# One-hots of destinations for the products of an edge layer: ScalarE from broadcast rows in place of TensorE transposes

### What does this kernel compute?

```python
x_e   = concatenate([h[src], h[dst], e], axis=1)        # 64 + 64 + 1 per edge
m     = relu(x_e @ W1 + b1) @ W2 + b2
h_new = segment_sum(m, dst, num_segments=3125)
# then
x = layernorm(x + layer0(x))
x = layernorm(x + layer1(x))     # relu(x[src] + edge_attr @ We + be), summed by dst
x = layernorm(x + layer2(x))     # 3 propagation steps over weighted edges
x = layernorm(x + layer3(x))     # 10 propagation steps with a dense matrix of the weights
```

### What was edited?

The destination rows (`dst_rows`) and the edge weights (`ew1_rows`), in the order of the columns of `OHT`, are two further inputs in DRAM; they are the same numbers as before in another order. Each superblock's rows are loaded into `OHT`: each half of the destinations broadcast to 48 partitions, and the two rows of edge weights below them, three DMAs more on SyncE's queue. ScalarE turns the destinations into the one-hot in place: |d - base - place|, then relu(1 - 2 that). The transposes, the copy of them, the column of weights beside `OH` and its VectorE copy are gone in layer 0; VectorE still makes `OH` for the segments. `OHT` and `QD` have 98 rows in place of 96. Ahead of the loop, the transposes and copies of edge weights are made on the unsorted path alone, and four small operations for the biases are added. The diff, cut:

```diff
@@ -64,9 +64,12 @@
 TINY = float(np.finfo(np.float32).tiny)
 
 
-C_ALL = 7
-V_DST, V_MIN, V_OVER, V_BASE, V_REL, V_CODE, V_WORST = 1, 2, 3, 6, 8, 14, 15
-B_NEXT, B_MIN, B_DST, B_WORST, B_EW, B_HI = 1, 2, 3, 4, 5, 6
+C_ALL = 8
+C_ROW = 2
+ROWS = 48
+KROW = 2 * ROWS + 2
+V_DST, V_MIN, V_OVER, V_BASE, V_REL, V_CODE, V_BIAS, V_WORST = 1, 2, 3, 6, 8, 14, 17, 18
+B_NEXT, B_MIN, B_DST, B_WORST, B_HI, B_EW = 1, 2, 3, 4, 5, 6
 L_HOLDS, L_ROW0, L_LOW, L_ROWS = 3, 4, 19, 21
 WARM = 12
 PER, SLICES, PARTS = 5 * P, 5, 3
...
@@ -175,8 +178,8 @@
         assert TABW + GT * (SLICES * P // 2 + 2 * P + NSB) + SLICES <= 3760 and NB * P == SLICES * PER
         G = at(o_g, 2, 8, FG)
         OH = at(o_oh, 2, 8, SPAN + 1)
-        OHT = at(o_oht, 2, 4 * P, parts=2 * (SPAN + 1))
-        QD = at(o_qd, 2, P, parts=2 * (SPAN + 1))
+        OHT = at(o_oht, 2, 4 * P, parts=KROW)
+        QD = at(o_qd, 2, P, parts=KROW)
         EAT = at(o_oht, 2, 256)
         WEBD = at(o_qd, 256)
         rel = at(o_rel, NSB * 8)
...
@@ -186,6 +189,8 @@
         base_row = at(o_base, NSB, parts=1).bitcast(i32)
         idx = at(o_idx, 2, 8).bitcast(i32)
         lo_row = at(o_lorow, NWIN, parts=1).bitcast(i32)
+        biasT = at(take(NSB), NSB, parts=2 * ROWS)
+        place = at(take(2), 2, parts=2 * ROWS)
 
 
         t = [o_wres]
...
@@ -507,8 +511,12 @@
                     sp.wait_ge(s.st_q, 32)
                     sp.wait_ge(r.pre[b], h + 1)
                     for half in range(2):
-                        sp.dma_start(QD[(SPAN + 1) * half:(SPAN + 1) * half + SPAN, b, F * half:F * half + F],
-                                     d_q[ds(base, SPAN), :]).then_inc(r.qd[b], 16)
+                        sp.dma_start(OHT[ROWS * half:ROWS * half + ROWS, b, :].bitcast(i32),
+                                     dst_rows[ds(i, 1), half, :].to_broadcast([ROWS, 4 * P])).then_inc(r.row[b], 16)
+                    sp.dma_start(OHT[2 * ROWS:KROW, b, :], ew1_rows[ds(i, 1), :, :].rearrange("o z e -> (o z) e")).then_inc(r.row[b], 16)
+                    for half in range(2):
+                        sp.dma_start(QD[ROWS * half:ROWS * half + ROWS, b, F * half:F * half + F],
+                                     d_q[ds(base, ROWS), :]).then_inc(r.qd[b], 16)
                 else:
                     sp.wait_ge(r.pre[b], h + 1)
                     sp.dma_start(EAT[:, b, :], eattr[:, ds(256 * i, 256)]).then_inc(r.ea[b], 16)
...
@@ -631,6 +640,7 @@
             g.memset(xT[F:F + 1, :], 1.0).then_inc(s.clear, 1)
             pool.wait_ge(s.clear, 2)
             g.iota(iota, pattern=[[1, P]], base=0, channel_multiplier=0, allow_small_or_imprecise_dtypes=True).then_inc(s.consts, 1)
+            g.iota(place[:, 0:1], pattern=[[0, 1]], base=0, channel_multiplier=1, allow_small_or_imprecise_dtypes=True).then_inc(s.consts, 1)
             pool.wait_ge(s.ld_dst, 16)
             g.tensor_scalar(dstC, dstN[0:NSB, :], float(N - 1), None, ALU.min).then_inc(s.dst_c, 1)
             g.memset(at(o_qd, 2, P), 0.0).then_inc(s.clear, 1)
...
@@ -734,6 +744,11 @@
                 prep(d.scalar_tensor_tensor(hiT, srcT, float(PER * part), hiT, ALU.is_ge, ALU.add))
             prep(d.scalar_tensor_tensor(codeT, hiT, float(-PER), srcT, ALU.mult, ALU.add))
             assert V_IN[0] == V_CODE
+            v.wait_ge(s.consts, C_ROW)
+            prep(d.tensor_scalar(place[:, 1:2], place[:, 0:1], float(ROWS), float(-ROWS), ALU.is_ge, ALU.mult))
+            prep(d.tensor_tensor(place[:, 1:2], place[:, 0:1], place[:, 1:2], ALU.add))
+            prep(d.tensor_scalar(biasT, bB[0:2 * ROWS, :], place[:, 1:2], -1.0, ALU.add, ALU.mult))
+            assert V_IN[0] == V_BIAS
             v.wait_ge(s.bc_t, B_WORST)
             prep(d.tensor_reduce(worst, banks[7][0:1, 0:NSB], AX, ALU.max))
             assert V_IN[0] == V_WORST
...
@@ -803,8 +818,9 @@
                 d.tensor_tensor(OH[:, b, :, 0:SPAN],
                                 rel[:, ds(8 * i, 8)].unsqueeze(2).to_broadcast([P, 8, SPAN]),
                                 iotaP[:, 0:SPAN].unsqueeze(1).to_broadcast([P, 8, SPAN]), ALU.is_equal).then_inc(r.oh[b], 1)
-                beside = OH[:, b][:, :, SPAN:SPAN + 1] if r is R[0] else G[:, b, :, F:F + 1]
-                d.tensor_copy(beside, ewflat[:, ds(8 * i, 8)].unsqueeze(2)).then_inc(r.oh[b], 1)
+                if r is R[0]:
+                    return
+                d.tensor_copy(G[:, b, :, F:F + 1], ewflat[:, ds(8 * i, 8)].unsqueeze(2)).then_inc(r.oh[b], 1)
 
             def source_one_hot(r, h, b):
 
...
@@ -1225,10 +1241,6 @@
             def store_q(lo_, hi_):
                 act.dma_start(d_q.rearrange("(a p) f -> p a f", p=P)[:, lo_:hi_, :], PQ[:, lo_:hi_, F:P]).then_inc(s.st_q, 16)
             store_q(0, 16)
-            act.wait_ge(s.bc_t, B_EW)
-            for half in range(2):
-                a.activation(ewall.rearrange("p i k -> p k i")[:, 4 * half:4 * half + 4, :],
-                             banks[2 + half][:, 0:4 * NSB].rearrange("p (k i) -> p k i", i=NSB), ACT.Copy).then_inc(s.ew_c, 1)
             act.wait_ge(s.bc_t, B_HI)
             a.activation(hiS, banks[5][:, 0:GT * NSB].rearrange("p (z i) -> p z i", z=GT), ACT.Copy).then_inc(s.hi_c, 1)
 
...
@@ -1248,19 +1260,21 @@
             act.dma_start(xa, x.rearrange("(a p) f -> p a f", p=P)).then_inc(s.ld_x, 16)
             act.dma_start(beB, be.rearrange("(o f) -> o f", o=1).to_broadcast([P, F])).then_inc(s.ld_wts, 16)
 
-            def product_copy(r, h, b):
-
-                act.wait_ge(r.tr[b], h + 1 + 1)
-                act.wait_ge(r.pre[b], h + 1)
-                a.activation(OHT[:, b, :], psT[0:2 * (SPAN + 1), :], ACT.Copy).then_inc(r.trc[b], 1)
+            def one_hot_rows(r, i, h, b):
+
+                act.wait_ge(r.row[b], 48 * (h + 1))
+                spot = OHT[0:2 * ROWS, b, :]
+                a.activation(spot, spot.bitcast(i32), ACT.Abs, bias=biasT[:, ds(i, 1)]).then_inc(r.oht[b], 1)
+                act.wait_ge(r.oht[b], 2 * h + 1)
+                a.activation(spot, spot, ACT.Relu, bias=ones[0:2 * ROWS, :], scale=-2.0).then_inc(r.oht[b], 1)
 
             def superblock(r, i, h, b, k, kh, q, mb, qh, more):
+                hn, bn = following(h, b)
+                if more and r is R[0]:
+                    one_hot_rows(r, i + 1, hn, bn)
                 act.wait_ge(r.add[b], h + 1 + 1)
                 rows_ = G[:, b, :, 0:F]
                 a.activation(rows_, rows_, ACT.Relu).then_inc(r.relu[b], 1)
-                hn, bn = following(h, b)
-                if more and r is R[0]:
-                    product_copy(r, hn, bn)
                 if k is not None:
                     act.wait_ge(s.pair_t[b], kh + 1 + 1)
...
@@ -1424,28 +1443,17 @@
                 last.then_inc(s.pq_t, 1)
             pe.wait_ge(s.prep_v, V_OVER)
             t.transpose(banks[7][0:1, 0:NSB], over[:, 5:6], ident[0:NSB, 0:NSB]).then_inc(s.bc_t, 1)
-            pe.wait_ge(s.ld_ew1, 16)
-            pe.wait_ge(s.pq_c, 7)
-            by_edge(2, ew1N, s.bc_t)
             pe.wait_ge(s.prep_v, V_CODE)
             for z in range(GT):
                 last = t.transpose(banks[5][:, NSB * z:NSB * z + NSB], hiT[0:NSB, z, :], ident[0:NSB, 0:NSB])
             last.then_inc(s.bc_t, 1)
             pe.wait_ge(s.ld_wtsq, WTSQ)
 
-            def transposes(r, h, b):
-                hp, bp = (h, 1) if b == 0 else (h + 1, 0)
-                pe.wait_ge(r.oh[b], 2 * h + 2)
-                for j in range(4):
-                    last = t.transpose(psT[0:2 * (SPAN + 1), P * j:P * j + P],
-                                       OH[:, b, 2 * j:2 * j + 2, :].rearrange("p k c -> p (k c)"), ident)
-                last.then_inc(r.tr[b], 1)
-
             def products(r, h, b):
 
                 pe.wait_ge(r.add[b], h + 1)
                 if r is R[0]:
-                    pe.wait_ge(r.trc[b], h + 1)
+                    pe.wait_ge(r.oht[b], 2 * (h + 1))
                     pe.wait_ge(r.qd[b], 32 * (h + 1))
                     for j in range(4):
                         last = t.matmul(psPre[:, P * j:P * j + P], OHT[:, b, P * j:P * j + P], QD[:, b, :], start=True, stop=True)
...
@@ -1466,11 +1474,8 @@
 
             def superblock(r, i, h, b, k, kh, q, mb, qh, more):
                 hn, bn = following(h, b)
-                if more and r is R[0]:
-                    pe.wait_ge(r.trc[b], h + 1)
-                    transposes(r, hn, bn)
                 pe.wait_ge(r.relu[b], h + 1)
-                pe.wait_ge(r.oh[b], 2 * h + 2)
+                pe.wait_ge(r.oh[b], (1 if r is R[0] else 2) * (h + 1))
                 pe.wait_ge(r.agg[b], h + 1)
                 for j in range(8):
                     last = t.matmul(psSeg[0:F + 1, 64 * b:64 * b + SPAN], G[:, b, j, 0:F + 1], OH[:, b, j, 0:SPAN],
...
@@ -1694,6 +1700,9 @@
         args.append(nc.dram_tensor(f"in_{name}", a.shape, mybir.dt.from_np(a.dtype), kind="ExternalInput").ap())
     arrays["in_x_T"] = np.ascontiguousarray(arrays["in_x"].T)
```

(33 more changed lines are left out.)

### What does the profiler show before the change?

The page is one execution under the profiler, slowest core; times in us unless marked ns, Lnnn a source line. Parts: engine busy times, 40 slices in busy tenths (PEclk is TensorE's granted clock), DMA queues, the critical chain, the costliest instruction groups (busy, mean ns, idle before and its releaser), DMA issues.

```text
span 2765.8 us, 60094 instructions
## 1 busy us (share of the span) xinstructions
PE 2619.3 (95%) x18663; PEld 1740.0 (63%) x18663; DVE 1800.9 (65%) x3704; ACT 401.8 (15%) x871; POOL 1158.7 (42%) x1229
## 2 busy tenths in 40 slices
PE   6899999999999599999999997499999999998998
PEld 5688888888888488888888885333333333333333
DVE  5688888888888699999999996585521111111114
ACT  2122222222222111111111111100100000000001
POOL 4466666666666377777777774000000000000000
PEclk9999999999999799999999998699999999999999
DMA  4222333232223333333333332299999989898997
GB/s 110 45 60 60 60 60 61 59 61 59 61 59 58 65 78 78 78 78 92 82 78 77 78 77 52 73 359 363 343 337 350 351 300 352 301 351 310 351 348 269
DMA packets 405567, 448.18 MB, mean 162 GB/s; under 512 B 183648, under 2 KB 222662, under 8 KB 402235
## 3 DMA queue, kind: packets, MB, share of 16 engines
q1 hardware_dynamic: 352778, 377.18, 42.9%
q0 software_dynamic: 38784, 39.79, 8.2%
q10 hardware_dynamic: 13920, 30.00, 3.1%
HBM read 416.44 MB, written 30.36 MB: 162 GB/s over the span
## 4 chain that ended last, share of the span: by engine, by line
PE 92%; DVE 3%; DMA 2%; issue 1%; ACT 1%; SPq 0%; DVEq 0%; ACTq 0%
PE bank L1464 31%; PE bank L1642 30%; PE bank L1487 11%; PE bank L1476 7%; PE bank L1451 4%; PE bank L1455 3%; PE bank L1615 2%; PE bank L1440 2%; PE bank L1646 1%; DMA arena<-in_edge_weight 1%; DMA arena<-d_w 0%; PE bank L1596 0%; PE bank L1591 0%; ACT arena L1380 0%; PE bank L1578 0%
## 5 line engine op out<-in xcount | busy, mean ns | idle before, releaser
L1642 PE MATMUL bank<-arena 128*64 128x512 f32 (+1 forms) x4368 | 895.4, 545 | 57.4 <-DVE arena L1065 33.3
L1464 PE MATMUL bank<-arena 128*128 128x320 bf16 x6090 | 881.6, 301 | 7.4 <-DVE arena L813 7.4
L1464 PEld LDWEIGHTS bank<-arena 128*128 128x128 bf16 x6090 | 597.8, 98 | 249.9 <-DVE arena L813 9.2
L650 POOL DMA_INDIRECT arena<-d_p,arena x606 | 573.4, 946 | 300.3 <-issue 252.3
L650 POOL DMA_INDIRECT arena<-d_t,arena x606 | 571.9, 944 | 235.4 <-issue 180.7
L1642 PEld LDWEIGHTS bank<-arena 128*64 128x64 f32 x4368 | 315.7, 136 | 546.5 <-issue 489.0
L1110 DVE TENSOR_TENSOR arena<-bank,arena 128x256 f32<-128x256 f32 (+1 forms) x70 | 27.8, 397 | 600.5 <-PE bank L1615 600.4
L1487 PE MATMUL bank<-arena 128*128 128x150 f32 x2352 | 335.4, 291 | 0.0
L1487 PEld LDWEIGHTS bank<-arena 128*128 128x128 f32 x2352 | 319.8, 189 | 5.3
L820 DVE SCALAR_TENSOR_TENSOR bank<-arena,bank 128x320 f32<-128x320 f32 x404 | 222.5, 552 | 136.4 <-PE bank L1464 136.2
L813 DVE TENSOR_TENSOR arena<-arena,bank 128x1280 bf16<-128x1280 f32 x203 | 299.5, 1475 | 0.0
(11 more groups left out here) (199 smaller groups left out, 1560.6 us busy)
## 6 DMA issues: line engine op xcount, KB each, us to landing
arena<-d_w SPq DMA_DIRECT2D x312, 1024.0 KB, 8.6
arena<-d_code SPq DMA_DIRECT2D x203, 128.0 KB
d_w<-arena ACTq DMA_DIRECT2D x24, 1024.0 KB
arena<-in_edge_attr SPq DMA_DIRECT2D x101, 128.0 KB
arena<-d_p,arena POOLq DMA_INDIRECT x606
arena<-d_t,arena POOLq DMA_INDIRECT x606
arena<-d_rec SPq DMA_DIRECT2D x588, 4.0 KB
arena<-in_src SPq DMA_DIRECT2D x202, 4.0 KB
```

The lines of the kernel that those rows point to most:

```text
L650: g.indirect_dma_start(G[:, b, j, 0:F], None, table, bass.IndirectOffsetOnAxis(ap=idx[:, b, j:j + 1], axis=0)).then_inc(r.g[b], 16)
L1464: last = t.matmul(psY[g], SOH[:, g, a_, :], X[:, a_, z, :, :], start=a_ == z == 0, stop=a_ == SLICES - 1 and z == PARTS - 1)
L1642: last = t.matmul(banks[t_ % 4][F * (n % 2):F * (n % 2) + F, 0:w_], old[:, n, :], right, start=n < 2, stop=False)
```

### How long did it take before?

| | before |
|---|---|
| median of 3 runs | 2766.6 us (2766.12 to 2767.44) |
| profiled execution | 2767.72 us, span 2765.8 us |
| TensorE matmul busy | 2619.3 us, 95% |
| VectorE busy | 1800.9 us, 65% |
| GpSimd busy | 1158.7 us, 42% |
| ScalarE busy | 401.8 us, 15% |
| granted TensorE clock, mean | 0.973 |
| chain that ended last | PE 92%, DVE 3%, DMA 2% |
| of it the transposes (L1440) | 2% |
| of it the products of layer 0 (L1451) | 4% |

### Faster or slower?

The kernel needs nearly the same time, 0.18% less.

| | before | after |
|---|---|---|
| median, 39 runs each | 2766.96 us (2763.93 to 2771.24) | 2762.4 us (2757.62 to 2764.77) |
| ratio | | 0.9982 (0.9977 to 0.9987) |
| span of the profiled execution | 2765.8 us | 2760.9 us |

The kernel gained 5 us where 41 were forecast. The small number hides two large ones of opposite sign.

A forecast was written before the change was run, and what follows sets the result against it. TensorE was taken to bound layer 0, at 7.72 us a superblock: 2766.6 - 43 = 2723.6 us, and with a little for SyncE's queue waits and row landings 2726 us as likeliest, range 2719 to 2752 us.

The forecast's parts named there:

- 43 us of transposes: Layer 0, TensorE: the four transposes removed, 0.44 us a superblock over 97 superblocks, 43 us saved.
- the one on SyncE's queue: Layer 0, SyncE: 6.25 us of issues plus three at 0.33 us make 7.2 us, under TensorE's 7.72 us.
- TensorE loses 0.44 us a superblock: Layer 0, TensorE: a superblock goes from 8.16 us of matmuls without gap to 7.72 us, the transposes gone.
- strongest way to the other side: Layer 0, SyncE: address costs make issues 8.0 to 8.7 us, setting the pace; at 8.7, about 2819 us; slower overall 0.07.
- ScalarE's added 0.6 us is hidden: Layer 0, ScalarE: one 0.60 us activation becomes two of about that length; rows can be early, so 0.6 us hidden.
- GpSimd and VectorE follow: Layer 0: both keep up with 7.72 us, since layer 1 has the same work at 7.56 us a superblock.
- Ahead of the loop, even within 2 us: Ahead of layer 0's loop: removed copies and added small operations balance within 2 us.

### Why was the prediction wrong: SyncE's issues took the pace of layer 0, and a loop far away moved in the instruction stream?

**The main cause.** The forecast was 2726 us, from 2766.6 us less 43 us of transposes; measured was 2762.4 us. The step that failed is the one on SyncE's queue: that three more issues make its sequence 7.2 us and so fit under TensorE's 7.72 us. They do not fit: with them SyncE waits for nothing from 300 to 700 us, and its own sequence of issues, 8.42 us, becomes the length of a superblock. The number that shows it: with the three loads moved from SyncE's queue to ScalarE's and the rest kept, the kernel took 2686.03 us in place of 2762.4 us, and layer 0 took 795.4 us from first to last products in place of 873.6 us. On the same loads the DMA engines were never the limit (their mean share was 0.38 after and 0.39 with the loads on ScalarE's queue): what was short was time to issue. The Trainium skill, Perfetto Trace Analysis, DMA Optimizations, says that where the issuing engine is filled with descriptor generation rather than transfer, spreading the DMAs over the engines that can issue may help; here it was worth 76 us.

**TensorE loses 0.44 us a superblock: right in kind, too small.** The forecast took TensorE's superblock before as 8.16 us of matmuls with no gap. The mean is 8.20 us, since superblocks of about 8.17 and 8.23 us take turns, and a wait is hidden in it. With the three loads on ScalarE's queue the mean is 7.60 us, 0.60 us less. 0.44 us are the transposes. The rest is a wait of the products for ScalarE's copy of the transposes: in 48 superblocks from 300 to 690 us before, the weight loads of the products began 0.22 to 0.27 us after the end of the copy, while their distance from the end of the segments' weight loads changed between 0.06 and 0.18 us. With the copy gone the products begin 0.92 us after the segments in place of 1.08 us. The chain of waits showed TensorE alone all the same, since ends of matmuls are modelled. The whole change, with the loads moved, takes 57.5 us out of layer 0.

**SyncE: four terms mis-sized.** The forecast took 6.25 us from the first issue of a superblock to the end of its last, plus three times 0.33 us, 7.2 us, under 7.72 us. Measured:
- the 6.25 us were one of the shortest superblocks; the mean before was 6.46 us;
- the three loads take 499.19 - 497.78 = 1.41 us in the kernel after, 0.47 us each, not 0.33 us: the gap behind each issue belongs to its price;
- the two loads of Q grew from 0.65 us to 0.78 us with one row more, 48 in place of 47; with 47 rows and the new loads beside them they took 0.62 us;
- the time from the last issue of a superblock to the first of the next was left out. In the kernel after it is 0.18 us and 0.64 to 1.06 us in turn, 0.46 us on average. Before, it was hidden in SyncE's wait for VectorE.

6.46 + 1.41 + 0.13 + 0.46 = 8.46 us, against 8.42 us measured over 47 superblocks. Over the part of layer 0 with pair work TensorE went from 118.2 us (first pair matmul) to 916.6 us (last products), 798.4 us for not quite 95 superblocks: 8.4 us each. The forecast had named this very path as its strongest way to the other side and priced it at 8.0 to 8.7 us. That the measured 8.42 us lies in there is in part luck: it took 0.25 to 0.5 us for the address of each load, and a load cost 0.14 us more than its 0.33 us; the gap between superblocks and the longer mean made up the rest. It gave this path a small chance because it compared a span inside one superblock with a period.

**ScalarE's added 0.6 us is hidden: right.** The two activations took 0.72 us each rather than 0.60 us, but with the loads on its own queue ScalarE held TensorE's segments for 1.0 us in 400. In the kernel after, ScalarE does stand ahead of the segments in the wait list; it is the messenger, waiting 90.8 us in 400 for the last row to land.

**GpSimd and VectorE follow: right.** At 7.58 us a superblock TensorE filled 200.00 us of 200 in both steady stretches.

**Ahead of the loop, even within 2 us: right**, 1.8 us later.

**What nobody had in the sum: 27.5 us in layers 2 and 3.** The change removes 81 instructions from TensorE's stream ahead of the loop of layer 3 (counted in the built program). A turn of that loop is two products; the trace counts 1,562 matmuls and weight loads in it, and the built program about 1,590 instructions. Before, each of the three turns from one pass of the loop to the next cost about 9 us, 6.7 to 7.4 of them standing with nothing to wait for and most of the rest at the lower clock: the three products with a turn took 80.8, 81.2 and 81.8 us against 71.96 us, 28.0 us in all. After, the loop turns with no load of instructions from 2230 to 2680 us. That the place decides was shown both ways: 82 instructions put back ahead of the loop brought the kernel after from 2762.4 to 2789.64 us and the packets of instructions from 35 to 63, and 176 added to the kernel before brought it from 2767 down to 2739.43 us and the packets from 63 to 36. What was added both times are transposes that nobody reads. With the loop in either place the change itself costs the same: 2789.64 us against 2767 us, and 2762.4 us against 2739.43 us, about 23 us each.

The Trainium skill, Runtime: NRT & Kernel Launch, Instruction fetch mechanics, gives TensorE an instruction memory of 128 KiB, filled in blocks of 16 KiB, which are 256 instructions; that would be eight blocks. By that figure, as an estimate, a loop of 1,590 instructions is 6.2 blocks long and can touch seven or eight of them according to where it starts, and 176 + 81 = 257 instructions are a shift by one block. The packets of 16 KB and the two padded runs agree with a limit of that kind, though no run here measured it directly. The same section says that prefetch is purely sequential and that a taken branch outside a window of two blocks forces a load; here the measurement decides otherwise for TensorE, since the loop turned three times with no packet on that queue for 450 us.

The two errors cancel: +20.7 and +1.8 us in layer 0 and -27.5 us behind it leave -5 us. That the kernel came out faster at all is an accident of place: with the loop put back the change as made is slower than before, ratio 1.0079. SyncE's longer gap comes once in two superblocks and its longest, 1.05 to 1.06 us, once in 16; two superblocks are the body of the inner loop and 16 of the outer in the source, so these gaps fall in step with the turns of the loops, though no run takes the loops away. What stays open is why 48 rows cost more to issue than 47, and why the instructions of the loop are loaded anew in one place and not in the other.

### What carries over to other kernels?

When a change adds DMAs to a queue, compare the issuing engine's whole period, from first issue to first issue with its waits taken out and as a mean over many, with the bound of the loop, and price an issue by the distance to the next, not by its length. If it comes near, put the issues on an engine that idles: the same loads cost 78 us on SyncE's queue and nothing that TensorE could see on ScalarE's. And when a stage whose source is untouched changes its time, look at the instruction queue and at waits put down to "issue" at loop turns; pad the stream to tell place from cause before the gain is credited to the edit.

### What did the runs show of the hardware?

- A loop of about 1,590 instructions on TensorE turned with no instruction load in one place and cost about 9 us a turn, with 28 more packets of 16 KB, when it started 81 instructions later; 176 instructions that nobody reads, put ahead of it, took 27.7 us off a kernel.
- After such a stall of 4.86 us the next eight matmuls ran at the lower clock (granted 0.50), 3.68 us in place of 1.8 us.
- TensorE's weight loads that needed ScalarE's result began 0.22 to 0.28 us after ScalarE's copy had ended, in two kernels.
- With nothing to wait for, SyncE's queue took 0.18 us from the end of the last issue of a superblock to the first of the next, and 0.64 to 1.06 us every second time.
- Two issues of a load of 47 rows of 256 bytes took 0.62 to 0.65 us on SyncE's queue, of 48 rows 0.78 to 0.80 us, in two kernels each.
- Abs and Relu in place over 96x512 words of SBUF took 723 ns; the copy of the same size out of PSUM took 596 ns.
